# Between attention and the plain feed-forward layer: first statistics and power, the wait for the last stores, and the order of GpSimd's opening

**Trace summary.** The page is one execution under the profiler, slowest core; times in us unless marked ns, Lnnn a source line. Parts: engine busy times, 40 slices in busy tenths (PEclk is TensorE's granted clock), DMA queues, the critical chain, the costliest instruction groups (busy, mean ns, idle before and its releaser), DMA issues. The chain is left out here.

```text
span 2766.3 us, 46266 instructions
## 1 busy us (share of the span) xinstructions
PE 2639.3 (95%) x17072; PEld 2037.0 (74%) x17088; DVE 1697.8 (61%) x3341; ACT 1024.1 (37%) x2160; POOL 1025.2 (37%) x756
## 2 busy tenths in 40 slices
PE   7975999999999999969999999999999999999997
PEld 2434777777777777657888888888787887888775
DVE  9976777777777777756444444445554564565443
ACT  1114666666666666611111111111223232322222
POOL 1005677776777777533100110012222322322210
PEclk9997999999999999989999999999999999999998
DMA  4234564655646555531111011103333343244311
GB/s 173 107 132 128 164 194 139 188 154 180 189 144 188 145 185 164 153 105 54 31 31 31 1 31 31 31 1 124 115 103 106 111 134 125 89 130 126 104 46 38
DMA packets 212972, 305.99 MB, mean 111 GB/s; under 512 B 14604, under 2 KB 93516, under 8 KB 210064
## 3 DMA queue, kind: packets, MB, share of 16 engines
q1 hardware_dynamic: 211662, 301.99, 35.3%
q0 software_dynamic: 1088, 1.05, 0.2%
HBM read 268.94 MB, written 34.04 MB: 110 GB/s over the span
## 5 line engine op out<-in xcount | busy, mean ns | idle before, releaser
L815 POOL TENSOR_TENSOR at_bias<-at_bias,at_mask 128x1024 f32<-128x1024 f32 x224 | 483.0, 2160 | 247.3 <-DMA at_bias<-in_fside_Bx16xSxS 245.9
L1180 DVE CUSTOM_DVE_ANT_0 at_bias<-at_bias,at_bank_score 128x512 f32<-128x512 f32 x512 | 338.4, 682 | 186.9 <-PE at_bank_score L1046 140.3
L96 PE MATMUL ff_bank_out<-ff_WH,ff_gH 128*128 128x512 f32 x1024 | 407.9, 398 | 1.9 <-DVE ff_gL L1939 1.9
L96 PE MATMUL ff_bank_hid<-ff_hH,ff_WH 128*128 128x512 f32 x1024 | 402.2, 393 | 2.8 <-DVE ff_WL L1892 2.8
L1667 ACT ACTIVATE ff_g<-ff_bank_hid,ff_b1c 128x512 f32<-128x512 f32 x256 | 175.5, 686 | 607.7 <-PE ff_bank_hid L98 607.7
L98 PE MATMUL ff_bank_out<-ff_WH,ff_gL 128*128 128x512 f32 x1024 | 400.3, 391 | 0.0
L97 PE MATMUL ff_bank_out<-ff_WL,ff_gH 128*128 128x512 f32 x1024 | 399.9, 391 | 0.0
L97 PE MATMUL ff_bank_hid<-ff_hL,ff_WH 128*128 128x512 f32 x1024 | 399.8, 390 | 0.0
L98 PE MATMUL ff_bank_hid<-ff_hH,ff_WL 128*128 128x512 f32 x1024 | 399.7, 390 | 0.0
L1939 DVE TENSOR_TENSOR ff_gL<-ff_g,ff_gH 128x512 fp32r<-128x512 f32 x256 | 178.7, 698 | 348.9 <-ACT ff_g L1667 344.4
L1566 POOL TENSOR_SCALAR ff_WH<-shared 128x1024 fp32r<-128x1024 f32 x144 | 177.1, 1230 | 568.9 <-PE ff_bank_out L98 330.5
(11 more groups left out here) (310 smaller groups left out, 4282.2 us busy)
## 6 DMA issues: line engine op xcount, KB each, us to landing
at_bias<-in_fside_Bx16xSxS SPq DMA_DIRECT2D x256, 512.0 KB, 3.8
shared<-in_L_cond_Wi SPq DMA_DIRECT2D x128, 256.0 KB, 2.9
shared<-in_L_cond_Wo SPq DMA_DIRECT2D x128, 256.0 KB, 3.0
shared<-x_after_layer SPq DMA_DIRECT2D x64, 256.0 KB, 5.2
st_f<-in_x SPq DMA_DIRECT2D x8, 1024.0 KB, 6.9
x_after_attention<-shared SPq DMA_DIRECT2D x32, 256.0 KB, 2.3
shared<-x_after_attention SPq DMA_DIRECT2D x32, 256.0 KB, 4.4
shared<-in_L_cond_W SPq DMA_DIRECT2D x32, 256.0 KB, 3.0
```

Source lines behind the costliest of these rows:

```text
L96: pe.matmul(out, wh, xh, start=first, stop=False)
L815: pool.tensor_tensor(bias[i % NB][:, :, :], bias[i % NB][:, :, :], mask[:, i // 2 % R, :].unsqueeze(1).to_broadcast([P, 2, S]), ALU.add).t ...
L1180: dve.tensor_tensor_reduce(t, t, pS[u % HC][:, :], -1.0, 3.0e38, ALU.add, ALU.min, nmax[:, u % 4:u % 4 + 1]).then_inc(s_max, 1)
```

**Starting point.**

| | before |
|---|---|
| median of 3 runs (lowest to highest) | 2770.02 us (2769.93 to 2770.68) |
| the profiled execution: its time, its span | 2768.22 us, 2766.3 us |
| TensorE matmul busy | 2639.3 us, 95% of the span |
| VectorE / ScalarE / GpSimd busy | 61% / 37% / 37% |
| last store of attention on the DMA engines | until about 1194.1 us |
| GpSimd's opening of the plain layer, from 1195.90 us: identity | 0.65 us |
| fills of ones, mhalf, phalf, later, and the selection on later | 2.5 us |
| six issues of loads (b1, b2, g2, beta2, U, V) | 4.8 us |
| the power | 1.05 us |
| granted clock in 1180 to 1200, 1200 to 1220, 1220 to 1240 us | 0.77, 0.63, 1.00 |

**Reference program.**

```python
def _ln(x):                      # over the last axis, eps 1e-5
    return (x - mean(x)) / sqrt(var(x) + EPS)

# layer 1: attention, then the plain feed-forward
x = _ln(src) * (1.0 + scale) + shift
...                              # q, k, v, scores + attention_bias, masked softmax
x = x + (ctx @ Wo + bo)          # end of the attention phase
h = _ln(x) * g2 + beta2          # start of the plain layer
ff = _gelu2(h @ W1 + b1) @ W2 + b2
x = x + ff
# layer 2: per batch an expert's feed-forward, _ln, gamma, beta
# layer 3: Gram-Schmidt of U and V (32 columns each), low-rank response with a gate
```

**Change tried.** The first statistics of the plain layer (four bn_stats, the aggregation, the addition of 1e-5) are made by VectorE in attention's last batch at units 40 to 44, and the power by GpSimd at unit 49; their tiles live through both phases. The wait for attention's last stores moves from the end of attention to the plain layer's loads of batch 1. GpSimd's opening issues the loads first (g2 and beta2 ahead of b1 and b2), makes the high parts of the first two weight units, and only then the fills and the selection. Counts of later waits shift by one.

```diff
--- before.py
+++ after.py
@@ -545,7 +545,7 @@
     names.clear()
 
 
-def attention(nc, a, x_in, x_out, ada_rows, shared, s_rows, s_weights, s_next):
+def attention(nc, a, x_in, x_out, ada_rows, shared, s_rows, s_weights, s_next, s_st, next_norm):
 
 
 
@@ -647,7 +647,8 @@
         s_invx = sem("inverses_repeated")
         s_ch = sem("ctx_high_made")
         s_cl = sem("ctx_low_made")
-        s_st = [sem(f"row{r}_stored") for r in range(R)]
+        s_next_stats, s_next_mv, s_next_var = sem("next_stats_made"), sem("next_mean_var_made"), sem("next_var_eps_made")
+        next_stats, next_mv, next_var, next_rstd = next_norm
 
 
 
@@ -761,8 +762,6 @@
                             sp.dma_start(x[0][:, r, :], rows_at(x_out, 0)[:, r, :]).then_inc(s_next, 16)
 
             batches(sp, body)
-            for r in range(R):
-                sp.wait_ge(s_st[r], 16 * B)
 
         @blk.gpsimd
         def _(pool):
@@ -841,6 +840,9 @@
                         add_mask(m, i)
                     if nxt and u == 27:
                         power(n + 1)
+                    if n == B - 1 and u == 49:
+                        pool.wait_ge(s_next_var, 1)
+                        pool.tensor_tensor(next_rstd[:, :], next_var[:, :], mhalf[:, :], ALU.pow)
                     if it == 2 and (prev or c > 0) and (cur or c == 0):
                         pool.wait_ge(s_inv, n * C + c)
                         wait_count(pool, s_ip, n * C + c - 1)
@@ -1148,6 +1150,19 @@
                 dve.tensor_scalar(mneg[:, :], mv[:, :, 0], -1.0, None, ALU.mult).then_inc(s_var, 1)
                 dve.tensor_scalar(var[:, :], mv[:, :, 1], 1e-5, None, ALU.add).then_inc(s_var, 1)
 
+            def next_row_stats(r):
+                if r == 0:
+                    dve.wait_ge(s_next, 16 * R)
+                dve.bn_stats(next_stats[:, r, :], x[0][:, r, :]).then_inc(s_next_stats, 1)
+
+            def next_mean_var():
+                dve.wait_ge(s_next_stats, R)
+                for r in range(R):
+                    t = dve.bn_aggr(next_mv[:, r, :], next_stats[:, r, :])
+                t.then_inc(s_next_mv, 1)
+                dve.wait_ge(s_next_mv, 1)
+                dve.tensor_scalar(next_var[:, :], next_mv[:, :, 1], 1e-5, None, ALU.add).then_inc(s_next_var, 1)
+
             def x_low(n, slot, m):
                 dve.wait_ge(s_xh, n * C + m + 1)
                 dve.tensor_tensor(xL[slot][:, m, :], bank_of("x", m)[:, :], f32(xH[slot][:, m, :]), ALU.subtract).then_inc(s_xl, 1)
@@ -1266,6 +1281,10 @@
                         k_low(n, c + 1)
                     if make and it == 12:
                         copy_vT(n, c + 1)
+                    if n == B - 1 and 40 <= u < 40 + R:
+                        next_row_stats(u - 40)
+                    if n == B - 1 and u == 44:
+                        next_mean_var()
                     if nxt and u in stats_at:
                         row_stats(n + 1, 1 - slot, stats_at[u])
                     if nxt and u == 26:
@@ -1277,7 +1296,7 @@
     names.clear()
 
 
-def feed_forwards(nc, a, x_in, x_mid, x_out, uv, shared, s_first):
+def feed_forwards(nc, a, x_in, x_mid, x_out, uv, shared, s_first, s_before, norm):
 
 
 
@@ -1302,11 +1321,8 @@
         gL = [sb(f"gL{s}", [P, S], F32R) for s in range(2)]
         b1c = sb("b1c", [P, 3, FC])
         b2b = sb("b2b", [P, D])
-        stats = sb("stats", [P, R, 6])
-        mv = sb("mv", [P, R, 2])
-        var = sb("var", [P, R])
+        stats, mv, var, rstd = norm
         mhalf = sb("mhalf", [P, R])
-        rstd = sb("rstd", [P, R])
 
         g2c = sb("g2c", [P, 2, C])
         prod = sb("prod", [P, 2 * C, RANK])
@@ -1438,6 +1454,8 @@
         @blk.sync
         def _(sp):
             def load_row(n, r):
+                if n == 1:
+                    sp.wait_ge(s_before[r], 16 * B)
                 wait(sp, s_st[n % 2][r], n // 2 * 16)
                 src = rows_at(x_in, n) if n < B else rows_at(x_mid, n - B)
                 sp.dma_start(x[n % 2][:, r, :], src[:, r, :]).then_inc(s_x[n % 2], 16)
@@ -1540,18 +1558,10 @@
         @blk.gpsimd
         def _(pool):
             identity(pool, ident, s_id)
-            pool.memset(ones[:, :], 1.0).then_inc(s_cm, 1)
-            pool.memset(mhalf[:, :], -0.5).then_inc(s_cm, 1)
-            pool.memset(phalf[:, :], 0.5).then_inc(s_cm, 1)
-            pool.memset(later[:, :, :], 1.0).then_inc(s_cm, 1)
-            pool.wait_ge(s_cm, 4)
-
-            pool.affine_select(out=later[:, :, :], in_=later[:, :, :], compare_op=ALU.is_ge, fill=0.0, base=-1,
-                               pattern=[[-1, RANK], [1, RANK]], channel_multiplier=0).then_inc(s_cm, 1)
-            for dst, src in ((b1c[:, 2, :], a["L1_cond_b1"].rearrange("(f p) -> p f", p=P)),
-                             (b2b[:, :], a["L1_cond_b2"].rearrange("(a n) -> a n", a=1).to_broadcast([P, D])),
-                             (g2c[:, 0, :], a["L1_cond_g2"].rearrange("(c p) -> p c", p=P)),
-                             (g2c[:, 1, :], a["L1_cond_beta2"].rearrange("(c p) -> p c", p=P))):
+            for dst, src in ((g2c[:, 0, :], a["L1_cond_g2"].rearrange("(c p) -> p c", p=P)),
+                             (g2c[:, 1, :], a["L1_cond_beta2"].rearrange("(c p) -> p c", p=P)),
+                             (b1c[:, 2, :], a["L1_cond_b1"].rearrange("(f p) -> p f", p=P)),
+                             (b2b[:, :], a["L1_cond_b2"].rearrange("(a n) -> a n", a=1).to_broadcast([P, D]))):
                 pool.dma_start(dst, src, allow_slow_non_contiguous=True).then_inc(s_const, 16)
             for g, name in enumerate(("L3_cond_U", "L3_cond_V")):
                 pool.dma_start(uv[:, :, :].rearrange("p (c g) r -> p c g r", g=2)[:, :, g, :],
@@ -1567,7 +1577,7 @@
 
             def power(k):
 
-                pool.wait_ge(s_var, k)
+                pool.wait_ge(s_var, k - 1)
                 pool.tensor_tensor(rstd[:, :], var[:, :], mhalf[:, :], ALU.pow).then_inc(s_rstd, 1)
 
             def bias(n):
@@ -1612,8 +1622,18 @@
                                   a["L3_cond_resp_w"].rearrange("(c p) r -> p c r", p=P))):
                     pool.dma_start(dst, src, allow_slow_non_contiguous=True).then_inc(s_const, 16)
 
-            power(1)
-            for g in range(highs_by(-1)):
+            first_highs = highs_by(-1)
+            high(0)
+            high(1)
+            pool.memset(ones[:, :], 1.0).then_inc(s_cm, 1)
+            pool.memset(mhalf[:, :], -0.5).then_inc(s_cm, 1)
+            pool.memset(phalf[:, :], 0.5).then_inc(s_cm, 1)
+            pool.memset(later[:, :, :], 1.0).then_inc(s_cm, 1)
+            pool.wait_ge(s_cm, 4)
+
+            pool.affine_select(out=later[:, :, :], in_=later[:, :, :], compare_op=ALU.is_ge, fill=0.0, base=-1,
+                               pattern=[[-1, RANK], [1, RANK]], channel_multiplier=0).then_inc(s_cm, 1)
+            for g in range(2, first_highs):
                 high(g)
             for n in range(BATCHES):
                 if n == B - 1:
@@ -1764,6 +1784,8 @@
             def gram_schmidt(n, f):
                 if f % 4 == 1:
                     i = n * GS + f // 4
+                    if i == 0:
+                        pe.wait_ge(s_cm, 5)
                     pe.wait_ge(s_prod, i + 1)
                     if f == 1:
                         pe.wait_ge(s_h32, (n + 1) * C)
@@ -1900,12 +1922,12 @@
 
             def mean_var(k, eps):
 
-                dve.wait_ge(s_stats, k)
+                dve.wait_ge(s_stats, k - 1)
                 dve.sem_inc(s_passed, 1)
                 for r in range(R):
                     t = dve.bn_aggr(mv[:, r, :], stats[:, r, :])
                 t.then_inc(s_mv, 1)
-                dve.wait_ge(s_mv, k)
+                dve.wait_ge(s_mv, k - 1)
                 dve.tensor_scalar(var[:, :], mv[:, :, 1], eps, None, ALU.add).then_inc(s_var, 1)
 
             def ln_stats(n):
@@ -1913,7 +1935,7 @@
                 row_stats(x[n % 2], n + 1, 1e-5)
 
             def ln_apply(n):
-                dve.wait_ge(s_rstd, n + 1)
+                wait(dve, s_rstd, n)
                 wait(dve, s_tr, n * C)
                 for r in range(R):
                     t = dve.tensor_scalar(xn[:, r, :], x[n % 2][:, r, :], mv[:, r, 0:1], rstd[:, r:r + 1], ALU.subtract, ALU.mult)
@@ -2068,7 +2090,7 @@
                         t = dve.scalar_tensor_tensor(xs[:, r, :], xs[:, r, :], mv[:, r, 0:1], gamma_b[:, :], ALU.subtract, ALU.mult)
                     t.then_inc(s_gam, 1)
                 if f == 2:
-                    dve.wait_ge(s_rstd, B + n + 1)
+                    dve.wait_ge(s_rstd, B + n)
                     dve.wait_ge(s_gam, n + 1)
                     dve.wait_ge(s_bl, n * 16 + 16)
                     for r in range(R):
@@ -2101,7 +2123,7 @@
                     dve.wait_ge(s_resp, n * R + r + 1)
                     dve.scalar_tensor_tensor(xs[:, r, :], pt[r % 2][:, :], gate[:, 5:6], xs[:, r, :], ALU.mult, ALU.add).then_inc(s_fin, 1)
 
-            ln_stats(0)
```

(8 more changed lines are left out.)

**Effect.** About level: a run takes 0.19% less time than it did.

| | before | after |
|---|---|---|
| median of 20 runs (lowest to highest) | 2769.97 us (2767.32 to 2772.21) | 2764.52 us (2761.03 to 2767.90) |
| ratio, 95% interval | | 0.9981 (0.9974 to 0.9987) |
| the profiled execution: its time, its span | 2768.22 us, 2766.3 us | 2766.08 us, 2764.4 us |
| TensorE / VectorE / ScalarE / GpSimd busy | 95% / 61% / 37% / 37% | 96% / 62% / 37% / 37% |

The kernel became faster by 5.3 us (interval 3.6 to 7.2 us), 0.19% of the whole. 8.3 us were forecast. 2764.52 us lies 0.7 us inside the upper end of the range, and the gain so near to 0.2% that it stands on the border between "faster" (0.87) and "within 0.2%" (0.11). The two profiled executions alone differ by 2.1 us only, so the hand-over is read by distances inside each trace and not by times from the start.

A forecast was written before the change was run, and what follows sets the result against it. Bound by a serial hand-over, not an engine: TensorE waits for normalised rows, constants and a first split weight. 2770.0 - 8.6 (earlier first weight product) + 0.3 (last attention batch) = 2761.7 us, range 2759.3 to 2765.2.

The forecast's parts named there:

- faster: The forecast's outcome that the whole kernel gets faster, beyond the band within 0.2%; chance 0.87.
- within 0.2%: The forecast's outcome that the whole time stays within 0.2% of the kernel before; chance 0.11.
- The wait for the last stores: Attention's end: without waiting for the last stores' landing about 1.6 us go, the plain layer opening near 1194.3 instead of 1195.94.
- The cost in the last attention batch: Last attention batch: some 4 us of added VectorE and GpSimd work cost 0 to 1 us, taken as 0.3.
- The opening to the first product: Plain layer's start: opening near 1194.3, first weight product near 1203.5 instead of 1212.11, 8.6 us earlier including the stores' wait.
- ScalarE's start: Plain layer's opening: the out bias, issued fourth, lands 3.4 us after its issue, near 1201, and ScalarE starts only then.
- VectorE's splits beside GpSimd: Plain layer's opening: GpSimd's fills and selection (2.5 us) leave the path; two splits follow ScalarE's start before the first product.
- the first weight's low part: End of the opening's weight preparation: after the high part at 1200.8, the low part takes 1.21 us, ending at 1202.0.
- TensorE's clock: Around the first products: the clock may rise a microsecond earlier or later; no term in the sum.
- The feared other side: Hand-over: statistics delay scores TensorE waits for, late constants hold ScalarE until 1210, together about 2772 us; slower 0.02.

**Why the forecast had the direction and two thirds of the size.**

**The main cause.** The kernel is faster because TensorE idles less between attention and the plain layer: from attention's last addition to the first product with a weight it takes 14.23 and 14.25 us in two traces of the changed kernel, against 19.97 and 19.98 us in two of the kernel before. These 5.7 us stand against a measured gain of 5.3 us (3.6 to 7.2). With one part taken back at a time, the distance grows by 1.8 us for the wait for the stores, by 2.6 us for statistics and power, and by 0.7 us for GpSimd's order; that is 5.1 of the 5.7 us, and the rest only shows when the parts are together. The times of these three kernels lie above the changed kernel's 2764.52 us as well, at 2769.87, 2766.25 and 2766.65 us; the first lost 4 to 5 us where the distance grew by 1.8, and that surplus is not explained.

**The wait for the last stores: right.** The forecast took 1.6 us off. The plain layer opens 1.98 us after the last addition instead of 3.76, and with this wait alone put back 3.74 us: 1.8 us, all of it passed on to the first product.

**The cost in the last attention batch: right.** The forecast allowed 0.3 us, with 0 to 1 as bounds, since VectorE had slack. From the first stored row of that batch to its last reciprocal it takes 85.77 to 85.80 us in the four traces without the statistics and 86.22 to 86.31 us in the six with them: 0.48 us.

**The opening to the first product: mis-sized, and this is the step that failed.** The forecast put the first product about 9.2 us after the opening (16.21 before); it came after 12.25 us. The saving of this term was 3.96 us instead of 7.0. The changed kernel's trace shows where the 3.0 us stand.

- *ScalarE's start.* The forecast took the out bias's landing time of 3.4 us from the kernel before and let ScalarE start about 6.7 us after the opening. The load was issued 3.7 us after the opening and landed 4.6 us later, the other loads of GpSimd's queue after 3.6 to 4.9 us instead of 2.3 to 4.2, and ScalarE started at 8.3 us: 1.6 us. With the old order of GpSimd's opening put back the out bias took 3.4 us again. That the weights' loads, issued by SyncE within 2 us of the opening, hold back the earlier constants fits both, but no run removed them.
- *VectorE's splits beside GpSimd.* The forecast moved the fills and the selection off GpSimd's front and counted their 2.5 us as gone. They moved beside the first split of h, whose cast took 1.32 us instead of 0.43 and whose low part took 1.63 us instead of 0.69: 1.8 us.
- *Behind the splits* the first product followed after 0.15 us, where the kernel before had 0.49: 0.3 us back.

These do not add as causes, for the later one covers the earlier. In four traces with the selection beside the low part of h (the changed kernel twice, the wait for the stores put back, ScalarE waiting for two constants only) the low part ended 0.53 to 0.54 us behind GpSimd's selection, and the first product started 0.15 us after that, whether ScalarE had started 8.3, 8.6, 8.5 or 6.3 us after the opening. So the end of the selection, 11.6 us after the opening in the changed kernel, set the first product, and the late constants stood beside it. With ScalarE waiting for g2 and beta2 only, the first product came 1.1 us earlier; but the selection ended 1.1 us earlier too, since GpSimd's second high part ran straight behind the first and not behind VectorE's low part, and which of the two gave the 1.1 us is not shown. With the fills and the selection moved behind the third high part on top of that, the low part took 0.69 us and the first product came another 0.94 us earlier, 10.20 us after the opening. Of the 1.0 us that are left to the forecast's 9.2, 0.84 are the first weight's low part: the forecast had it at 1.21 us, and beside GpSimd's second high part it took 2.05. This last is read from the trace; no run took that high part away.

This is also why the opening's new order, the part of the change that looks like 2.5 us, was worth 0.7 us: put back alone, it moved the first product from 12.25 to 12.99 us after the opening. The splits were then short (0.41 and 0.69 us), but the first weight's low part took 2.05 us.

In the changed kernel's trace the low part of h (issued at 1207.59, ended at 1209.22) ends 0.54 us after GpSimd's selection (1207.35 to 1208.68): most of its 0.69 us lies behind the selection, as if it had waited for it whole, and not run at a lower rate beside it. The Trainium skill, "SBUF — State Buffer", section "Who interferes with whom", says that a VectorE instruction with two inputs in SBUF contends with a GpSimd instruction that reads SBUF, and that the shared port pair is an exclusive lock; 1.63 us against 0.69 and the end behind the selection agree with it.

**What was left out of the sum: TensorE's clock.** The forecast named it as a microsecond either way. Behind the first product TensorE ran at the lower of its two levels, 1.2 GHz (granted clock 0.50, a product of 512 columns every 0.43 us instead of 0.23), for 1.4 to 2.7 us in the four traces whose transposes of batch 0 run in one go (the kernel before twice, its tiles moved, statistics put back). In the six whose first half of the transposes runs early, so that TensorE then waits 2.7 to 5.6 us for ScalarE, it was 3.4 to 5.8 us. That this wait is the reason is argued and not shown. From the first product to the first output product the changed kernel took 8.65 and 9.00 us against 8.28 and 8.42, so from the last addition to the first output product it gains 5.0 to 5.5 us and not 5.7. The two kernels with a still earlier first product kept only part of their lead there, 0.3 to 0.6 of 1.1 us and 1.0 to 1.4 of 2.1 us, for another reason: ScalarE's table load of 1.28 us started only behind TensorE's first group of products, and 0.75 and 0.9 us were lost between the 24th product with W1, the last before it, and the first output product.

**What was left out: the end of attention.** From attention's last reciprocal to its last addition, a stretch whose products run partly at the lower clock level, it took 11.52 and 10.42 us in the kernel before, 11.71 and 11.50 in the changed one, and 12.39 us in the two kernels with the earlier first product. The change does not touch its instructions; a cause is not shown.

**What was left out: the plain batches.** Each of the first plain batches takes 92.62 us instead of 92.52 in all the kernels whose statistics tiles stand outside the phases, also in the one where nothing else was changed. Over the six distances between the first seven batches' stores this is 0.6 us.

The account, then: from the first store of attention's last batch to the first output product it took 125.55 and 124.59 us before and 120.81 and 121.03 us after, a gain of 3.6 to 4.7 us in which the cost of the statistics and the end of attention are contained. Less 0.6 in the plain batches this is 3.0 to 4.1 us, against a measured gain of 5.3 (3.6 to 7.2), where the second measurement gave 6.9 (4.4 to 9.4). It reaches the first interval and stays below the second; a gain of 1 to 2 us or more that no trace shows is possible and stays open. By the account alone the kernel would have come out at 2766 to 2767 us, outside the forecast's range of 2759.3 to 2765.2: that 2764.52 lies inside it is in part luck. Also open is why the two kernels with the earlier first product measured 2769.04 and 2766.97 us and not less than 2764.5. Single traces of one kernel differ by 2.8 us up to the first store of attention's last batch and by 2.4 us behind the first output product (the changed kernel's two traces).

**The feared other side did not come.** Of the two ways to a slower kernel, statistics that hold TensorE and constants that come late, both were there, but small: the first cost 0.48 us, and the constants let ScalarE start 8.3 us after the opening, 1.6 us later than forecast, where the feared case had it some 16 us after it.

**What to carry to other kernels.**

When work is taken off an engine's front in a serial hand-over, write down where it goes and what runs beside it there: here fills and a selection of 2.5 us on GpSimd moved beside VectorE's splits, and the new order gave 0.7 us. One wait for several constants lets the slowest of them gate the first user, and landing times read from one issue order need not hold in another (3.4 us became 4.6). A semaphore of their own for the constants that are needed first let ScalarE start 2.0 us earlier, but look at what follows the wait that is split off: here a table load of 1.28 us slid behind it onto the path. To judge a change of some us in a kernel of 2.8 ms, measure distances between neighbouring events in each trace: from the opening to the first product they repeated within 0.1 us, while stretches in which TensorE's clock changes differed by 1 to 2 us, and whole executions of one kernel by 5 to 7 us.

**What the runs showed of the hardware.**

- Loads from GpSimd's queue took 2.3 to 4.2 us from issue to landing in the four traces where the first of them was issued 3.1 to 3.8 us after the opening, and 3.4 to 5.0 us in the six where it was issued 0.8 us after it.
- Beside GpSimd's selection on 128x1024 (1.33 us), VectorE's subtraction of two 128x512 tiles took 1.63 us instead of 0.69 and ended 0.53 to 0.54 us behind it, in four traces. Beside GpSimd's fill of 128x1024 (0.95 us) a cast of 128x512 took 1.05 to 1.32 us instead of 0.41 to 0.43, in three.
- A subtraction on VectorE and a conversion on GpSimd, both on 128x1024, met in six traces: where VectorE's started first it took 1.23 us and GpSimd's 1.6 to 2.0 us instead of 1.0 (three traces); where GpSimd's started first, VectorE's took 2.05 us (three).
- Moving four small tiles (160 bytes per partition) ahead of the others made each plain batch 0.10 us longer with the same instructions, and the difference stood mostly in one group of matmuls, 399 against 397 ns; what about the addresses does it, no run tells.
- TensorE's products of 512 columns started every 0.43 us (0.63 us each) at a granted clock of 0.50 and every 0.23 us (0.40 us each) at 1.00. With a gap of 2.7 to 5.6 us between two halves of the transposes the lower level lasted 3.4 to 5.8 us after the first product, against 1.4 to 2.7 us without the gap; that the gap is the cause is not shown.
- In the first plain batch TensorE waits 2.6 us for VectorE. In the 10 us around this wait the granted clock was 1.00, 0.83 or 0.66 with the same instructions, and the batch took 91.9, 92.5 to 92.9, or 94.2 us.
